# A third PSUM bank for building adjacency blocks, and a dense third split around the logits

### What does this kernel compute?

```python
def gcn_layer(h, W, b):
    h = h @ W.T + b
    msg = norm * h[row]                  # norm = dinv[row] * weight * dinv[col]
    out = jax.ops.segment_sum(msg, col, num_segments=n)
    return jax.nn.relu(out)

x = x + gcn_layer(gcn_layer(layernorm(x), W1, b1), W2, b2)

tokens = layernorm(x)
probs = softmax(tokens @ router_w.T)     # 8 experts, the top 2 kept and normalised in combine
out = tokens
for e in range(E):
    h = gelu(tokens @ w1[e] + b1[e])
    out = out + combine[:, e:e + 1] * (h @ w2[e] + b2[e])
x = x + out
```

### What was edited?

In layer one the building of blocks goes round three PSUM banks (3, 6 and 7) in place of two, so that a side waits for the copy of the side three before it. Bank 3 was the place of the turned table rows; these now share bank 2 with the product. The order of the work in a body changes on VectorE, ScalarE and TensorE: batches 6 and 7 are built before the group's turn, the product of the gathered tile follows them, its row is turned after 16 of the 49 applied blocks, and ScalarE's table row comes after all copies of its slot. In layer two the second piece of a round's third is split: four blocks go between the transpose and the logits, the rest between the second hidden product and the first expert product. The indices of layer two's first four groups are loaded at the start of layer one's program.

```diff
+BLOCKS_AHEAD = 16
 PIECE = 9
+MIDDLE = 4
...
-        def pe_part_0(pe, x_, m, later=nothing):
+        def pe_part_0(pe, x_, m, later=nothing, latest=nothing):
             x_.pe_y(pe, m)
             later()
             x_.pe_logits(pe, m)
             x_.pe_hidden(pe, m, 0)
             x_.pe_hidden(pe, m, 1)
+            latest()
             x_.pe_expert(pe, m, 0)
...
-            own_p, row_p, field_p = bank[4][:, 0:D], bank[3][:, 0:D], bank[4][:, D:2 * D]
-            product_p, apply_p = bank[2][:, 0:D], bank[5][:, 0:D]
+            own_p, field_p = bank[4][:, 0:D], bank[4][:, D:2 * D]
+            product_p, row_p, apply_p = bank[2][:, 0:D], bank[2][:, D:2 * D], bank[5][:, 0:D]
+            build_banks = (bank[3], bank[6], bank[7])
+
+            def build_bank(j, b, side):
+                return build_banks[(2 * (j * BATCHES + b) + side) % len(build_banks)]
...
                 for side in range(2):
-                    wait_for(pe, s_block, first + (side - 1))
+                    wait_for(pe, s_block, first + (side - 2))
...
             def pe_product(pe, r):
                 pe.wait_ge(s_relu, r.q + 1)
                 wait_for(pe, s_v, r.q)
+                wait_for(pe, s_loop, r.loops)
...
             def act_body(act, i):
...
-                    act_block(act, i, j, built[0])
-                    if r:
-                        act_row(act, r)
-                    for b in built[1:]:
+                    for b in built:
                         act_block(act, i, j, b)
                     if s % 3 == 2:
                         act_fields(act, *dense_after(i, j, 1))
+                    if r:
+                        act_row(act, r)
 
             def pe_body(pe, i):
                 for s in range(SLOTS):
                     j, r, g = s // 3, rows_in(i, s), group_of(i, SLOTS, s)
-                    build = ((0, 1, 2), (3, 4, 5), (6, 7))[s % 3]
                     e.pe_sum(pe, g)
-                    if r:
-                        pe_own(pe, r, i * 3 + (1 + j))
-                    pe_build(pe, i, j, build[0])
-                    e.pe_turn(pe, g)
-                    if r:
-                        pe_product(pe, r)
-                    pe_build(pe, i, j, build[1])
-                    if r:
-                        pe_row(pe, r)
-                    for b in build[2:]:
-                        pe_build(pe, i, j, b)
+                    if s % 3 == 0:
+                        pe_build(pe, i, j, 0)
+                        e.pe_turn(pe, g)
+                        if r:
+                            pe_product(pe, r)
+                        pe_build(pe, i, j, 1)
+                        pe_build(pe, i, j, 2)
+                    if s % 3 == 1:
+                        dense = rows_in(i, s - 1)
+                        pe_build(pe, i, j, 3)
+                        e.pe_turn(pe, g)
+                        pe_build(pe, i, j, 4)
+                        if dense:
+                            pe_row(pe, dense)
+                        pe_build(pe, i, j, 5)
                     if s % 3 == 2:
+                        if r:
+                            pe_own(pe, r, i * 3 + (1 + j))
+                        pe_build(pe, i, j, 6)
+                        pe_build(pe, i, j, 7)
+                        e.pe_turn(pe, g)
                         pe_fields(pe, *dense_after(i, j, 1), i * 3 + j)
+                        if r:
+                            pe_product(pe, r)
                         pe_apply_start(pe, i, j)
-                        pe_apply(pe, range(TILES))
+                        pe_apply(pe, range(0, BLOCKS_AHEAD))
+                        if r:
+                            pe_row(pe, r)
+                        pe_apply(pe, range(BLOCKS_AHEAD, TILES))
...
                     for n in range(AHEAD):
                         e.sp_indices(sp, group_of(0, SLOTS, n))
+                    for n in range(4):
+                        e_second.sp_indices(sp, group_of(0, 6, n))
...
-            def third_of(pe, i, r):
+            def third_of(pe, i, r, stage):
 
                 d, third = (i, 2) if r == 0 else (i + 1, r - 1)
                 if not isinstance(d, int) or d < DENSE_2:
-                    pe_third(pe, d, third)
+                    if stage == 0:
+                        pe_third_opens(pe, d, third)
+                    if stage == 1:
+                        pe_blocks(pe, d, 2 * third + 1, 0, MIDDLE)
+                    if stage == 2:
+                        pe_blocks(pe, d, 2 * third + 1, MIDDLE, PIECE)
...
-                if third:
-                    third(i, r)
-                if this:
-                    part_0(eng, x_, this)
+                if third is None:
+                    if this:
+                        part_0(eng, x_, this)
+                else:
+                    third(i, r, 0)
+                    if this:
+                        part_0(eng, x_, this, lambda: third(i, r, 1), lambda: third(i, r, 2))
+                    else:
+                        third(i, r, 1)
+                        third(i, r, 2)
...
-                    for n in range(4):
-                        e.sp_indices(sp, group_of(0, 6, n))
                     sp_own(sp, 0)
```

More of the change, by code:

```diff
@@ L72 @@
 BATCHES = PAIRS // DENSE_BATCH
+BLOCKS_AHEAD = 16
 PIECE = 9
+MIDDLE = 4
 PIECES = 6
-assert BODIES * SLOTS == GROUPS_1 - 4 and GATHERED_1 == 3 * BODIES + 1 and DENSE_1 == 3 * BODIES
+assert 3 * 2 * BATCHES % 3 == 0 and BODIES * SLOTS == GROUPS_1 - 4 and GATHERED_1 == 3 * BODIES + 1 and DENSE_1 == 3 * BODIES
 assert GATHERED_1 + BODIES == GATHERED_2 and DENSE_2 == 2 * BODIES
@@ L79 @@
 Group = namedtuple("Group", "n slot turn lane lap")
-Row = namedtuple("Row", "q m dense own loop")
+Row = namedtuple("Row", "q m dense own loop loops")
 Tile = namedtuple("Tile", "k m dense")
@@ L1686, in gnn_ffn_kernel, with first_layer @@
         EARLY_PASSES = [k for k in range(PASSES) if k not in LATE_PASSES]
-        def first_layer(within, s_again):
+        def first_layer(within, s_again, e_second):
             part = lambda name, shape, dt=F32: within.enter_context(nc.sbuf_tensor(name, shape, dt))
@@ L1739, in row_of @@
                 if s % 3 == 2:
+                    loop = i * 4 + (-1, 1, 2)[j]
                     return Row(q=i * 6 + (2 * j - 1), m=i * 3 + (j - 1), dense=None, own=i * 6 + (2 * j - 1),
-                               loop=i * 4 + (-1, 1, 2)[j])
+                               loop=loop, loops=loop)
                 if s % 3 == 0:
@@ L1744, in row_of @@
                     return Row(q=i * 6 + (2 * j - 2), m=dense_tile(*before), dense=i * 3 + (j - 1), own=None,
-                               loop=i * 4 if j == 1 else None)
+                               loop=i * 4 if j == 1 else None, loops=i * 4 + (-1, 0, 2)[j])
                 return None
@@ L1813, in pe_build @@
                 for side in range(2):
-                    wait_for(pe, s_block, first + (side - 1))
+                    wait_for(pe, s_block, first + (side - 2))
                     for w in range(DENSE_BATCH // 2):
                         q = side * (DENSE_BATCH // 2) + w
-                        last = nc.tensor.matmul(bank[6 + side][:, w * 2 * TILES:(w + 1) * 2 * TILES],
+                        last = nc.tensor.matmul(build_bank(j, b, side)[:, w * 2 * TILES:(w + 1) * 2 * TILES],
                                                 low_hot[:, b % 2, q], spread_w[:, b % 2, q].rearrange("p o h -> p (o h)"),
@@ L1831, in act_block @@
                     nc.scalar.activation(adjacency[:, :, nodes].rearrange("p h n -> p n h"),
-                                         bank[6 + side][:, 0:DENSE_BATCH * TILES].rearrange("p (n h) -> p n h", h=TILES),
+                                         build_bank(j, b, side)[:, 0:DENSE_BATCH * TILES]
+                                         .rearrange("p (n h) -> p n h", h=TILES),
                                          ACT.Copy).then_inc(s_block, 1)
@@ L1956, in dve_body @@
                     j, r, g = s // 3, rows_in(i, s), group_of(i, SLOTS, s)
-                    hot = ((2, 3, 4), (5, 6, 7), ())[s % 3]
                     e.dve_place(dve, group_of(i, SLOTS, s + 1))
-                    if r:
-                        dve_own(dve, r, i * SLOTS + (s - 1))
-                    if hot:
-                        dve_hot(dve, i, j, hot[0])
+                    if s % 3 == 0:
+                        dve_hot(dve, i, j, 2)
+                        e.dve_add(dve, g)
+                        if r:
+                            dve_bias(dve, r)
+                        dve_hot(dve, i, j, 3)
+                        dve_hot(dve, i, j, 4)
+                    if s % 3 == 1:
+                        dense = rows_in(i, s - 1)
+                        dve_hot(dve, i, j, 5)
+                        e.dve_add(dve, g)
+                        dve_hot(dve, i, j, 6)
+                        if dense:
+                            dve_self_loops(dve, dense)
+                        dve_hot(dve, i, j, 7)
```

(96 more changed lines are left out.)

### What did one profiled run look like?

How to read it: one execution, slowest core, us unless ns; L and a number is a source line. 1 busy time by engine, 2 the same in 40 slices (tenths; PEclk the granted TensorE clock), 3 DMA queues, 4 the chain that set the end, 5 groups by cost and what they waited for, 6 DMA issues and landing times.

```text
span 3008.5 us, 61534 instructions
## 1 busy us (share of the span) xinstructions
PE 2659.8 (88%) x22088; PEld 2327.9 (77%) x22088; DVE 1330.3 (44%) x3224; ACT 994.6 (33%) x2061; POOL 2040.4 (68%) x1991
## 2 busy tenths in 40 slices
PE   4859998998988988889769999999999999999998
PEld 3648887887878878888557888888888878787876
DVE  8344544546445364554304343434343434343444
ACT  2522322323233232322103333333333333333344
POOL 3167776777767677777577777676676767676773
PEclk8869999999999999999879999999999999999999
DMA  4134444353535344444675545454545444544442
GB/s 158 61 104 148 145 142 129 104 174 94 188 87 173 102 141 141 135 141 136 205 241 152 157 143 155 133 155 132 153 132 151 134 150 139 149 136 148 136 117 59
DMA packets 192395, 419.86 MB, mean 140 GB/s; under 512 B 62999, under 2 KB 113823, under 8 KB 190195
## 3 DMA queue, kind: packets, MB, share of 16 engines
q0 software_dynamic: 94128, 257.16, 29.1%
q1 hardware_dynamic: 78579, 142.59, 14.2%
q10 hardware_dynamic: 19536, 17.86, 1.8%
HBM read 345.12 MB, written 72.33 MB: 139 GB/s over the span
## 4 chain that ended last, share of the span: by engine, by line
PE 42%; ACT 4%; issue 3%; POOL 1%; DVE 0%; DMA 0%; ACTq 0%; DVEq 0%; POOLq 0%
PE bank L1371 12%; PE bank L2151 12%; PE bank L1352 9%; PE bank L1654 5%; PE bank L1664 2%; ACT L1309 2%; PE bank L1340 1%; ACT hidden L1362 1%; POOL ring L1611 1%; ACT buf_a L1294 1%; ACT small L1309 1%; PE bank L1286 0%; PE bank L1257 0%; PE bank L1331 0%; PE bank L2144 0%
## 5 line engine op out<-in xcount | busy, mean ns | idle before, releaser
L1611 POOL DMA_INDIRECT ring<-table,idx x1936 | 1982.5, 1024 | 786.2 <-issue 580.2
L1855 PE MATMUL bank<-adjacency_tile,rows 128*128 128x128 f32 x4704 | 530.8, 275 | 0.0
L1855 PEld LDWEIGHTS bank<-adjacency_tile,rows 128*128 128x128 f32 x4704 | 528.9, 192 | 0.0
L1371 PE MATMUL bank<-moe_w_sb,hidden 128*128 128x256 f32 x1568 | 416.3, 391 | 57.7 <-ACT hidden L1362 57.7
L1817 PE MATMUL bank<-weights_by_block,source_low_hot 128*128 128x98 f32 x3072 | 400.3, 285 | 62.5 <-ACT adjacency_tile L1831 43.7
L1817 PEld LDWEIGHTS bank<-weights_by_block,source_low_hot 128*128 128x128 f32 x3072 | 379.3, 199 | 97.6 <-ACT adjacency_tile L1831 65.2
L1352 PE MATMUL bank<-buf_a,moe_w_sb 128*128 128x128 f32 x3136 | 412.2, 277 | 0.0
L1352 PEld LDWEIGHTS bank<-buf_a,moe_w_sb 128*128 128x128 f32 x3136 | 392.8, 192 | 10.2
L1362 ACT ACTIVATE hidden<-bank,moe_b_sb 128x128 f32<-128x128 f32 x784 | 240.1, 365 | 403.9 <-PE bank L1352 403.3
L1799 DVE TENSOR_TENSOR source_high_hot<-iota,record_fields 128x392 f32<-128x392 f32 x194 | 109.4, 564 | 576.1 <-PE bank L1817 541.9
L1371 PEld LDWEIGHTS bank<-moe_w_sb,hidden 128*128 128x128 f32 x1568 | 267.0, 190 | 122.4 <-issue 91.0
(11 more groups left out here) (211 smaller groups left out, 1965.2 us busy)
## 6 DMA issues: line engine op xcount, KB each, us to landing
adjacency<-adjacency_tile SPq DMA_DIRECT2D x16, 3136.0 KB, 11.5
adjacency_piece<-adjacency SPq DMA_DIRECT2D x80, 512.0 KB, 4.0
ring<-table,idx POOLq DMA_INDIRECT x1936
adjacency_piece<-adjacency SPq DMA_DIRECT2D x16, 576.0 KB
rows<-in_x SPq DMA_DIRECT2D x7, 896.0 KB, 12.2
table<-rows SPq DMA_DIRECT2D x7, 896.0 KB, 4.1
buf_a<-table SPq DMA_DIRECT2D x49, 128.0 KB
table<-buf_a ACTq DMA_DIRECT2D x49, 128.0 KB
```

What stands on the lines that cost most here:

```text
L1371: last = nc.tensor.matmul(expert_p[e % 2], hidden[e % 2][:, f * P:(f + 1) * P], store.moe_w2_sb[:, e, f, :], start=(f == 0), stop=(f == 1))
L1611: nc.gpsimd.indirect_dma_start(ring[:, g.slot * GROUP + c, :], None, table, bass.IndirectOffsetOnAxis(ap=idx[:, layer, g.lane, c:c + 1], a ...
L1855: last = nc.tensor.matmul(apply_p[:, k * P:(k + 1) * P], rows[:, h, k * P:(k + 1) * P], adjacency[:, h, :], start=False, stop=(h == TILES ...
```

### How long did it take before?

| | us |
|---|---|
| time, median of 3 runs (lowest to highest) | 3026.24 (3025.59 to 3034.2) |
| profiled execution, its own time | 3010.64 |
| span of that execution's profile | 3008.5 |
| TensorE matmul busy | 2659.8 (88%) |
| TensorE weight load busy (overlaps the matmuls) | 2327.9 (77%) |
| GpSimd busy | 2040.4 (68%) |
| VectorE busy | 1330.3 (44%) |
| ScalarE busy | 994.6 (33%) |

### What did the forecast say?

TensorE was taken to set layer two's time, with GpSimd capping the gain; 72 us in layer two, 30 in layer one and 12 between them sum to 114 us off 3026, giving 2912 us, range 2865 to 2965.

### Did it help?

New time over old: 0.9488, so faster.

The changed kernel takes 2877.35 us, median of 4 runs (2872.48 to 2878.02), against 3030.22 us for the kernel before in the same comparison: a ratio of 0.9488, 95% interval 0.9458 to 0.9517. The two profiled executions have spans of 3008.5 and 2875.5 us, 133.0 us apart; the medians are 153 us apart because the kernel before runs slower in most executions than in the profiled one (3008 to 3041 us over all its runs here).

The account below looks back on a forecast made before the run.

Parts of the forecast that it names:

- layer-one term: Layer one's 23 or so dense tiles: third bank and last batch built before the product fill part of TensorE's waits, 30 us.
- layer-two term: Layer two's rounds: eight blocks moved into TensorE's two holes give 82 us over 47 rounds, of which 72 us kept.
- GpSimd's bound: Layer two: 22 gathers at 0.946 us plus about 0.30 us issue take 27.5 us, just fitting a 27.8 us round.
- The step: Layer one: operands still come one after another, last copies still wait behind the own tile's relu; 30 us kept.
- the 89 us of listed waits: Layer one: sum of the three largest waits over some 23 dense tiles, nearly 4 us a tile, to be partly filled.
- The term for the crossing between the layers: Between the layers: loading layer two's indices ahead removes GpSimd's 18.1 us wait; reloading rows may take some back, so 12 us.

### Why was the prediction right in direction and range, and too small in its layer-one term?

The prediction was 2912 us, 2865 to 2965; measured were 2877.35 us, against 3030.22 us for the kernel before. It was a sum of three gains, 72 us in layer two, 30 us in layer one and 12 us between the layers, 114 us in all; the profiled spans are 133.0 us apart.

- **Main cause: idle time of TensorE was filled, in both layers.** In layer two that is worth 72 us: eight of the sixteen blocks that TensorE multiplies in a round anyway went into the two waits of the round, 0.55 us before the router logits and 1.19 us before the first expert product. With that split alone undone, both waits came back and the kernel took 2947.45 us. In layer one 57.6 us went, 50.4 of them idle time.
- **That the layer-two term came out at 72 us, as predicted, is in part luck.** The prediction had 82 us from filling the two waits in 47 rounds, and took 10 off for GpSimd without working them out. Measured, the 44 rounds with dense work fell from 29.82 to 27.97 us, about 81 us. The last four rounds, which have no dense work, rose from 23.7 to 27.3 us: there GpSimd, with no wait left but its own issue, sets the pace too, so 14.6 us were given back. The stretch from the last apply of layer one to the first round's transpose got 5.8 us shorter by the split.
- **GpSimd's bound was put a little too low.** The prediction had GpSimd's 22 gathers at 27.5 us a round, just under the 27.8 us that TensorE would then need. They took 27.97 us (0.967 us busy and 0.305 us of issue each), so GpSimd, and not TensorE, sets the rounds of the changed kernel. The proof: leaving out three blocks of dense work in every round took 58 us off layer two of the kernel before, and 5 us off that of the changed one.
- **The layer-one term was mis-sized: 30 us predicted, 57.6 us measured.** The step said that the last copies of a tile's adjacency would still wait behind the finished tile's relu and that the operands would still come one after another, so a third of the 89 us of listed waits would go. Both effects are there (the builds still wait 29.7 us for copies and 28.3 us for operands in 1100 us), but two whole waits went as well, the one before the apply and the one before the product, 23 us each: the turn of a summed group and the turned record fields of a later tile now run while the last copies finish. In all, TensorE's idle time over 23 dense tiles fell by 50.4 us and its busy time by 7.3 us.
- **What the prediction left out: the granted clock.** A PSUM bank is the place that TensorE builds one side of a batch in and that ScalarE copies it from. The new order of work without the third bank cut TensorE's idle time over the 23 tiles by 35.9 us and gained nothing in layer one, 1222.4 against 1222.0 us: the busy time on the same instructions rose by 36.2 us. More than half of the idle time that was left stood in one wait of 2.1 to 2.6 us at the end of each tile's building. In 17 of the 23 tiles TensorE ran at half its clock behind it, for 3 to 10 us; in all it spent 137 us at the lower level, against 49 us with three banks, where that wait is 1.2 to 1.5 us. With two banks and other work put into the wait the kernel took 2882.76 us, within 0.2% of the change. So in this order the third bank is worth 69 us, and 64 of them can be had without it. The Trainium skill, on the page TensorE: Matmul & The Clock Gate, section "A second HAM failure mode: psum-queue depth-cycling", tells of another kernel whose small idles between groups of matmuls, as it cycles through PSUM banks, made the clock swing between its two levels, at a cost in throughput. The trace agrees in kind: with two banks the granted clock swings between 1.00 and 0.50. Which waits bring it down is not settled. With two banks it did not fall in 6 tiles, behind waits of 2.13 to 2.49 us. The kernel before has a wait of 2.38 to 2.43 us in 14 of its 23 tiles and yet a mean clock of 0.98. With the wait filled, the clock still fell in a tile where 1.33 us were left, and did not in the next, with 1.69 us.
- **The term for the crossing between the layers was wrong: 12 us predicted, 1.4 us measured.** GpSimd's wait of 18.1 us was listed as one for the indices, and the prediction took most of it for their load. These are the first gathers of layer two, in the kernel before and in the changed one:

```profile
1503.87 0.94 POOL L1611 DMA_INDIRECT ring<-table,idx  x1 [18.07 <-DMA idx<-in_src]
...
1442.64 1.19 POOL L1614 DMA_INDIRECT ring<-table,idx  x1 [15.59 <-POOLq L2053]
```

In the kernel before the load was issued at 1500.71 us, only 3.2 us before the wait ended; until then GpSimd had waited for the end of layer one's program, whose last table rows were stored at 1497.87 us. With the indices in place it still waits 15.59 us there. Two kernels with the same layer two differ by 0.8 us in that part of the run, so the 1.4 us are hardly more than noise.

- **The medians are 153 us apart and not 133** because the kernel before runs at a lower clock in most executions than in the profiled one. Over 14 of its executions the time rises, almost without exception, as the mean granted clock falls, from 3008.15 us at 0.964 to 3040.63 us at 0.952; the profiled one has 0.964. The changed kernel's lie within 2872.48 to 2878.02 us, at 0.957 to 0.962. Two profiles put the difference into layer one: the same code took 27.5 us more over 23 tiles at 0.95 than at 0.98, while layer two ran at 1.00 in both. That it lies there in every execution is not shown.

### What carries over to other kernels?

Work that an engine must do anyway, in pieces with no one waiting for them, is best cut to the size of the waits on its path: here eight blocks moved into two waits were worth 72 us. The gain ends at the rate of the next engine, which can be estimated beforehand as its instructions per round times busy plus issue (27.5 us before the change, 27.97 measured). A third PSUM bank gained 25 us in layer one when it was added alone to the old order (46 us of the whole time by the medians); in the new order, filling the wait that it shortens did nearly as well, 64 us against 69. The Trainium skill says, on the page Perfetto Trace Analysis, section "Optimizing Tensor Performance", that independent groups of matmuls should rotate through different PSUM banks, so that one is emptied while the next group runs. The trace agrees: with the third bank alone the builds' wait for ScalarE's copies fell from 40.4 to 23.3 us in 1100 us. Compare busy time on equal instructions as well as idle time: where fewer idle microseconds bring no gain, look at the granted clock behind the longest wait that is left.

### What was not expected of the hardware?

With two banks, one wait of 2.13 us in a tile of 54 us was followed in the trace by about 10 us at a granted clock of 0.50 to 0.51; the same build of 16 matmuls took 3.73 us there and 1.93 us before it. A wait of 1.13 us stood 8 us ahead of it. In 6 tiles of 23 the same place, with waits of 2.13 to 2.49 us, had no such fall. In another execution of unchanged layer-one code the mean clock was 0.95 in place of 0.98, worth 27.5 us.
